# Attention stage: squares and sums of the head outputs taken per tile, a reciprocal in two parts, and constant matmuls in TensorE's pauses

**Trace summary.** How to read it: one execution, slowest core, us unless ns; L and a number is a source line. 1 busy time by engine, 2 the same in 40 slices (tenths; PEclk the granted TensorE clock), 3 DMA queues, 4 the chain that set the end, 5 groups by cost and what they waited for, 6 DMA issues and landing times. The chain is left out here.

```text
span 1141.8 us, 25087 instructions
## 1 busy us (share of the span) xinstructions
PE 803.4 (70%) x8912; PEld 621.0 (54%) x8912; DVE 574.6 (50%) x1909; ACT 369.9 (32%) x955; POOL 604.3 (53%) x594
## 2 busy tenths in 40 slices
PE   4566766631968999947556766633898838989896
PEld 2445655531536666635435644522687736768785
DVE  7543422128635666658543432128455535665552
ACT  2311211104863333332211211104255524325553
POOL 0378888870025666600478888860277730006775
PEclk9756986765979999969756897666999978998999
DMA  9923333356200000003623733356322240052222
GB/s 307 242 52 49 46 46 46 47 76 181 82 0 3 0 0 0 1 1 119 172 52 48 211 49 45 46 88 164 102 66 78 73 104 8 0 148 73 72 76 54
DMA packets 105653, 86.41 MB, mean 76 GB/s; under 512 B 9410, under 2 KB 96708, under 8 KB 104932
## 3 DMA queue, kind: packets, MB, share of 16 engines
q0 software_dynamic: 30816, 34.24, 16.0%
q1 hardware_dynamic: 74756, 51.15, 15.8%
HBM read 48.98 MB, written 36.37 MB: 75 GB/s over the span
## 5 line engine op out<-in xcount | busy, mean ns | idle before, releaser
L896 POOL DMA_INDIRECT sum<-s_y,s_index x128 | 204.1, 1594 | 39.0 <-issue 36.3
L1532 POOL DMA_INDIRECT s_got<-normed,s_source x78 | 77.1, 988 | 174.4 <-DVE s_target L1625 151.2
L875 POOL DMA_INDIRECT s_got<-dispatch,s_index x128 | 127.2, 994 | 52.9 <-issue 38.1
L592 DVE TENSOR_TENSOR s_y<-banks,s_weight 128x512 f32<-128x512 f32 x32 | 22.1, 692 | 154.0 <-POOLq L893 133.7
L1698 ACT ACTIVATE s_h_t<-banks,s_current 128x128 f32<-128x128 f32 x312 | 88.8, 373 | 5.8 <-PE banks L1806 5.5
L1820 PE MATMUL banks<-experts,s_h_t 128*128 x624 | 83.3, 276 | 2.8 <-DVE s_y L1651 2.8
L1806 PE MATMUL banks<-s_xs_t,s_current 128*128 128x128 f32 x624 | 85.0, 281 | 0.0
L1806 PEld LDWEIGHTS banks<-s_xs_t,s_current 128*128 128x128 f32 x624 | 81.7, 202 | 0.2
L1820 PEld LDWEIGHTS banks<-experts,s_h_t 128*128 128x128 f32 x624 | 75.8, 192 | 3.6 <-issue 3.5
L786 PE MATMUL banks<-s_gate_up,s_got_t 128*128 128x128 f32 x256 | 58.5, 400 | 22.0 <-ACT s_got_t L666 22.0
L997 POOL TENSOR_TENSOR s_gates<-s_z,const 128x512 f32<-128x512 f32 x32 | 33.5, 1048 | 76.3 <-DVE s_z L1072 76.3
(11 more groups left out here) (284 smaller groups left out, 1894.8 us busy)
## 6 DMA issues: line engine op xcount, KB each, us to landing
sum<-zeros SPq DMA_DIRECT2D x4, 2048.0 KB, 11.6
dispatch<-s_rows SPq DMA_DIRECT2D x8, 640.0 KB, 12.1
s_gate_up<-in_L_ffn_gate_up SPq DMA_DIRECT2D x2, 2048.0 KB, 11.2
s_down<-in_L_ffn_down SPq DMA_DIRECT2D x4, 1024.0 KB, 17.1
s_rows<-sum SPq DMA_DIRECT2D x8, 512.0 KB, 5.9
s_xn_t<-sum SPq DMA_DIRECT2D x8, 512.0 KB, 6.5
normed<-x_all SPq DMA_DIRECT2D x8, 512.0 KB, 5.4
normed<-s_xn SPq DMA_DIRECT2D x8, 512.0 KB, 6.8
```

What stands on the lines that cost most here:

```text
L875: pool.indirect_dma_start(got[:, step % RING, n % GROUP, :], None, dispatch, bass.IndirectOffsetOnAxis(ap=index[:, n:n + 1], axis=0)).then ...
L896: pool.indirect_dma_start(sums[expert % 2], bass.IndirectOffsetOnAxis(ap=index[:, c:c + 1], axis=0), y[:, step % 2, c % GROUP, :], None, c ...
L1532: pool.indirect_dma_start(got[:, n % XRING, :], None, normed, bass.IndirectOffsetOnAxis(ap=source[:, n:n + 1], axis=0)).then_inc(gathered[ ...
```

**Timings so far.**

| what | value |
|---|---|
| time, median of 3 (lowest, highest) | 1148.01 us (1142.51, 1148.97) |
| profiled execution, its span | 1143.55 us, 1141.8 us |
| TensorE matmul busy over the span | 803.4 us (70%) |
| VectorE, ScalarE, GpSimd busy over the span | 574.6 us, 369.9 us, 604.3 us |
| 380 to 480 us (the tile loop): TensorE busy, granted clock | 94.24 us, 1.00 |
| 320 to 330 us: TensorE busy, granted clock | 2.97 us, 0.76 |
| 330 to 340 us: TensorE busy, granted clock | 8.25 us, 0.50 |
| 495 to 500 us: TensorE busy, granted clock | 0.00 us, 0.59 |
| 500 to 505 us: TensorE busy, granted clock | 0.00 us, 0.50 |

**Task.**

```python
def rmsnorm(x, eps=1e-6):
    return x * jax.lax.rsqrt(jnp.mean(x * x, axis=-1, keepdims=True) + eps)
...
q, k, v = rmsnorm(x @ Wq), rmsnorm(x @ Wk), rmsnorm(x @ Wv)
g = x @ Wg
gt = jax.nn.log_sigmoid(x @ Wgt) / GATE_NORM
...
o, _ = chunk_gate_retention(qr, kr, vr, gtr, CHUNK)   # 16 heads of width 8, chunks of 32
o = rmsnorm(o)                                         # per head
o = o.transpose(0, 2, 1, 3).reshape(b, t, dim)
o = jax.nn.silu(g) * o
return o @ Wo
```

**Change tried.** Each tile's head output is squared by ScalarE at the end of its turn into one of two buffers, and VectorE sums those squares one turn later. The sums go into a table with one row more than there are tiles, since the first turn sums a cleared buffer. After the loop only the last tile's sum is left. The reciprocal of the root is taken for the first 8 tiles before the output groups begin, and for the other 24 tiles after the first two groups are scaled. TensorE runs matmuls on constants, whose result nobody reads, at the stage's start (12), after the projections (24), after the spread of the totals (4) and after the tile loop (14).

```diff
--- before.py
+++ after.py
@@ -122,7 +122,7 @@
         "gate_summed z_ready mid_vector mid_scalar cumulated totalled proj_copied0 proj_copied1 "
         "proj_copied2 proj_copied3 ss_ready0 ss_ready1 qkv_ready decayed_ready left_taken qkt_summed "
         "qkt_ready heads_ready gates_ready decay_summed decay_ready scores_summed probs_ready state_step "
-        "pv_ready carried cross_ready o_summed o_ready o_gated o_squared o_ss_ready o_rooted o_scale "
+        "pv_ready carried cross_ready o_summed o_ready squares_cleared o_gated o_squared o_ss_ready o_rooted o_scale "
         "on_ready ot_summed ot_ready out_summed x_updated",
         ""),
     "top1_moe": (
@@ -936,7 +936,8 @@
         state = s.sbuf("state", [P, 2, CHUNKS, CHUNK])
         o_ss, o_root = (s.sbuf(n, [P, TILES, HEADS]) for n in ("o_ss", "o_root"))
         o_n, o_t = (s.sbuf(n, [P, 2, BANK]) for n in ("o_n", "o_t"))
-        o_squares = s.sbuf("o_squares", [P, TILES, H])
+
+        o_squares, o_sums = s.sbuf("o_squares", [P, 2, H]), s.sbuf("o_sums", [P, TILES + 1, HEADS])
 
         (loaded, xn_ready, xt_summed, xt_ready, proj_summed, squared, gate_summed, z_ready,
          mid_vector, mid_scalar, cumulated, totalled) = s.sems(
@@ -947,14 +948,15 @@
          scores_summed, probs_ready, state_step, pv_ready, carried, cross_ready, o_summed, o_ready) = s.sems(
             "qkv_ready decayed_ready left_taken qkt_summed qkt_ready heads_ready gates_ready decay_summed decay_ready "
             "scores_summed probs_ready state_step pv_ready carried cross_ready o_summed o_ready")
-        (o_gated, o_squared, o_ss_ready, o_rooted, o_scale, on_ready, ot_summed, ot_ready, out_summed, x_updated) = s.sems(
-            "o_gated o_squared o_ss_ready o_rooted o_scale on_ready ot_summed ot_ready out_summed x_updated")
+        (squares_cleared, o_gated, o_squared, o_ss_ready, o_rooted, o_scale, on_ready, ot_summed, ot_ready, out_summed, x_updated) = s.sems(
+            "squares_cleared o_gated o_squared o_ss_ready o_rooted o_scale on_ready ot_summed ot_ready out_summed x_updated")
 
         xt_banks, gate_banks = [m.banks[:, 6 * n, :] for n in range(2)], [m.banks[:, n, :] for n in (5, 7)]
         proj_banks = [m.banks[:, 1 + u, :] for u in range(GROUP)]
         since_bank, to_end_bank = m.banks[:, 0, :], m.banks[:, 1, :]
         totals_bank, spread_bank = m.banks[:, 2, 0:P], m.banks[:, 3, 0:P]
 
+        filler_bank = m.banks[:, 4, :]
         left_banks, cross_banks = m.banks[:, 0:4, 0:CHUNK], m.banks[:, 0:4, CHUNK:2 * CHUNK]
         score_banks, pv_banks = m.banks[:, 0:4, P:2 * P], m.banks[:, 0:4, 2 * P:3 * P]
         decay_banks, qkt_bank, o_bank = [m.banks[:, 4 + n, :] for n in range(2)], m.banks[:, 6, 0:3 * P], m.banks[:, 7, 0:H]
@@ -1124,6 +1126,13 @@
                                             decay[:, u % 2].rearrange("p (r n) i -> p r (n i)", r=BANDS),
                                             ALU.mult).then_inc(probs_ready, 1)
 
+                def summed(t, u):
+
+
+                    nc.vector.tensor_reduce(o_sums[:, bass.ds(t, 1), :].rearrange("p n h -> p (n h)"),
+                                            o_squares[:, u, :].rearrange("p (h d) -> p h d", d=HD), AX,
+                                            ALU.add).then_inc(o_ss_ready, 1)
+
                 def turn(t, b, u):
                     if exists(t + 1, TILES):
                         carried_on(t + 1, 2 * b + (u + 1) // 2, (u + 1) % 2)
@@ -1133,7 +1142,11 @@
                     dve.wait_ge(cross_ready, ONE + t + 1)
                     dve.wait_ge(o_summed, ONE + t + 1)
                     nc.vector.tensor_tensor(qkvg[:, t, 0:H], o_bank, o_cross[:], ALU.add).then_inc(o_ready, 1)
-
+                    dve.wait_ge(o_squared, ONE + t)
+                    summed(t, (u + 1) % 2)
+
+                nc.vector.memset(o_squares[:, 1, :], 0.0).then_inc(squares_cleared, 1)
+                dve.wait_ge(squares_cleared, ONE + 1)
                 for t in range(3):
                     normed(t, t)
                 nc.vector.memset(state[:, 0, 0, :], 0.0)
@@ -1143,15 +1156,13 @@
                 turns(dve, turn, TILES, RING)
 
 
-                for n in range(2):
-                    dve.wait_ge(o_squared, ONE + n + 1)
-                    nc.vector.tensor_reduce(o_ss[:, HALF * n:HALF * n + HALF, :].rearrange("p n h -> p (n h)"),
-                                            o_squares[:, HALF * n:HALF * n + HALF, :].rearrange("p n (h d) -> p (n h) d", d=HD), AX,
-                                            ALU.add).then_inc(o_ss_ready, 1)
-                dve.wait_ge(o_ss_ready, ONE + 2)
-                nc.vector.tensor_scalar(o_ss[:], o_ss[:], 1.0 / HD, RMS_EPS, ALU.mult, ALU.add).then_inc(o_scale, 1)
+                dve.wait_ge(o_squared, ONE + TILES)
+                summed(TILES, (TILES + 1) % 2)
+                dve.wait_ge(o_ss_ready, ONE + TILES + 1)
+                nc.vector.tensor_scalar(o_ss[:], o_sums[:, 1:, :], 1.0 / HD, RMS_EPS, ALU.mult, ALU.add).then_inc(o_scale, 1)
                 dve.wait_ge(o_rooted, ONE + 1)
-                nc.vector.reciprocal(o_ss[:], o_root[:]).then_inc(o_scale, 1)
+
+                nc.vector.reciprocal(o_ss[:, 0:2 * GROUP, :], o_root[:, 0:2 * GROUP, :]).then_inc(o_scale, 1)
                 dve.wait_ge(o_scale, ONE + 2)
                 dve.wait_ge(o_gated, ONE + TILES)
 
@@ -1174,6 +1185,8 @@
 
                 for i in range(2):
                     scaled(i, i)
+                nc.vector.reciprocal(o_ss[:, 2 * GROUP:, :], o_root[:, 2 * GROUP:, :]).then_inc(o_scale, 1)
+                dve.wait_ge(o_scale, ONE + 3)
                 turns(dve, finished, GROUPS)
 
             @block.scalar
@@ -1239,19 +1252,15 @@
                     if exists(t + 2, TILES):
                         transposed_rows(t + 2, u + 2)
                         decays(t + 2, u)
+                    act.wait_ge(o_ready, ONE + t + 1)
+                    act.wait_ge(o_ss_ready, ONE + t)
+                    nc.scalar.activation(o_squares[:, u % 2, :], qkvg[:, t, 0:H], ACT.Square).then_inc(o_squared, 1)
 
                 for t in range(2):
                     transposed_rows(t, t)
                     decays(t, t)
                 turns(act, turn, TILES, RING)
 
-                act.wait_ge(mid_scalar, ONE + 7)
-                act.wait_ge(o_ready, ONE + TILES)
-
-
-                for n in range(2):
-                    nc.scalar.activation(o_squares[:, HALF * n:HALF * n + HALF, :],
-                                         qkvg[:, HALF * n:HALF * n + HALF, 0:H], ACT.Square).then_inc(o_squared, 1)
                 act.wait_ge(o_scale, ONE + 1)
                 nc.scalar.activation(o_root[:], o_ss[:], ACT.Sqrt).then_inc(o_rooted, 1)
 
@@ -1263,6 +1272,13 @@
 
             @block.tensor
             def _(pe):
+
+                def fill(count):
+
+                    for _ in range(count):
+                        nc.tensor.matmul(filler_bank, m.ones_bf[:], m.filler_bf[:], start=True, stop=True)
+
+                fill(12)
                 pe.wait_ge(loaded, ONE + 48)
 
                 def transposed(i, u):
@@ -1290,6 +1306,7 @@
                 turns(pe, projected, GROUPS)
                 for k in range(GROUP):
                     pe.wait_ge(proj_copied[k], ONE + GROUPS)
+                fill(24)
                 pe.wait_ge(mid_vector, ONE + 3)
                 flat = "p t h -> p (t h)"
 
@@ -1305,6 +1322,7 @@
                 pe.wait_ge(mid_vector, ONE + 5 + TILES // TILE_BLOCK)
                 nc.tensor.matmul(spread_bank, m.c("head_spread"), totals[:].rearrange("p n t c -> p (n t c)"),
                                  start=True, stop=True).then_inc(totalled, 1)
+                fill(4)
                 pe.wait_ge(mid_scalar, ONE + 7)
 
                 def carrier(bank):
@@ -1392,6 +1410,8 @@
                 scored(0, 0)
                 turns(pe, turn, TILES, RING)
 
+                fill(14)
+
                 def out_transposed(i, u):
 
                     pe.wait_ge(on_ready, ONE + i + 1)
```

**Effect.** New time over old: 0.986, so faster.

The changed kernel takes 1128.57 us (median of 4, 1127.39 to 1131.08) against 1146.98 us for the kernel before on the same chip. The ratio is 0.986, with a 95% interval of 0.9839 to 0.9882: 1.4% faster. That is 16 us of 1146.98 (13.5 to 18.5 us) by the ratio and 18.4 us by the medians. The predicted 1137 us was on the right side and too cautious. The measured median lies 1.4 us under the range's low end; the ratio applied to the 1148.01 us that the prediction started from gives 1132 us, inside it.

A forecast was written before the change was run, and what follows sets the result against it. The prediction took the attention stage's serial chain after the tile loop, while TensorE stands still, as wholly on the path. It summed 7.8 + 3 + 1 less 1, some 11 us: 1148.0 becomes 1137 us, range 1130 to 1143.

The forecast's parts named there:

- The chain, forecast 7.8 us: After the attention stage's tile loop: the serial work before the first scaled group falls from 11.1 to 3.3 us.
- the second part of the reciprocal: After the loop: the other 2.5 us of the reciprocal run while TensorE transposes, delaying the third scaled group; nothing charged.
- The loop, charged 1 us: Tile loop: added squares and sums should leave the turn at 4.85 us; 0 to 2 us charged for all 32.
- The strongest way to no gain: Tile loop: two new handshakes lengthen each turn by 0.45 us, 14 us over 32 turns, ending at 1151 us; slower: 0.02.
- The constant matmuls at the stage's start, forecast 1 us: Start of the attention stage: constant matmuls were to save 1 us.
- Those in the middle, forecast 2 to 4 us: Pause before the cumulated sums and the loop's preparation: full clock there was to save 2 to 4 us.
- The feared overrun: At half clock, 24 constant matmuls could overrun the middle pause by 4 us, 14 at the end by 1 or 2.
- 3 us net of all four groups: Attention stage: expected net gain of all four groups of constant matmuls together, 3 us.

The follow-up runs named there:

- the first profile of the change: The whole changed kernel against the kernel before, as first profiled: 1131.08 us in the profiled execution, median 1128.57 us, attention stage 240.54 us.
- the second profile: The same changed kernel run again, nothing altered, against the kernel before: 1125.91 us, ratio 0.9852, attention stage 238.63 us.

**Why the prediction was right in direction and short in size.**

The main cause of the measured 1.4% is that the chain of squares, sums, scale, root and reciprocal between the tile loop and the output groups, in which TensorE waited, became shorter. From the last head output to the first update of `x` it fell from 16.22 to 8.41 us. With that part of the change alone, and no constant matmul, the kernel took 1133.05 us against 1141.91 us (ratio 0.9917). The constant matmuls put alone into the kernel before brought 1136.22 us against 1141.91 us (ratio 0.9945).

- **The chain, forecast 7.8 us: right.** The prediction summed one square, one sum, scale, root and a quarter of the reciprocal beside a table load and got 3.3 us instead of 11.1, counted from the end of the last addition; counted so it measured 3.31 instead of 11.06 us. It took the first part of the reciprocal for 0.84 us and it was 0.95; the sum and the scale, 0.72 us, fell beside the table load. The parts up to the first update: with the reciprocal in one piece it came 2.0 us later, so the split brings 2.0 us, and squares and sums per tile up to 5.8 us, of which 0.46 are the clock's (4.41 instead of 4.87 us behind the first scaled group). The prediction charged nothing for the second part of the reciprocal, and that held: the time from the first scaled group to the first update was 4.87 us before and 4.81 us after. Before, VectorE waited in it for output matmuls at half clock (2.04 us right ahead of the update); after, it is filled by VectorE's own second reciprocal (2.55 us).
- **The loop, charged 1 us: nothing was due.** The square (0.31 us) and the sum (0.28 us) fell into waits of their engines. From the first head output to the 28th behind it the loop took 130.54 us before and 130.52 us after; the turns, told as 4.85 us in the prediction, are alternately 4.47 and 4.87 us, with and without them. The strongest way to no gain, 0.45 us more per turn by the new handshakes, did not happen: the sum follows an addition after which VectorE had waited 0.74 us for TensorE anyway.
- **The constant matmuls at the stage's start, forecast 1 us: this term was mis-sized.** They brought 2.5 us (45.0 us to the end of the projections with them, 47.4 us without). TensorE starts the real work 1.1 us later in the stage than before (282.68 less 277.55 us against 280.46 less 276.44 us), but the first transposes take 1.36 us instead of 2.05, and the first group's projections, 8 matmuls that ran mostly at half clock before, 3.68 us instead of 5.51.
- **Those in the middle, forecast 2 to 4 us: right.** From the end of the projections to the first head output it took 23.8 to 25.4 us in six profiles with them and 27.3 and 28.0 us in two without, 3.2 us less by the means. Measured on to the last head output the gain is blurred (167.7 us on average against 171.6 and 168.9 us), because the last three turns took 11.4 to 13.9 us by where the clock fell, in kernels with and without the change. The 4 behind the spread of the totals were never left out alone, so their share of this is open.
- **The feared overrun did not come.** The prediction set aside up to 4 us in case the 24 ran at half clock. They ran at full clock, in 5.34 us, and ended 0.15 us before the work that they bridge to. The 14 at the end ran mostly at half clock in one profile of the change (5.34 us for 14; in the other 2.97 us for the 13 on record) and overran a little: the first transposes began 1.26 us after the first scaling, against 0.74 us without the 14. That too was hidden by VectorE's second part of the reciprocal.
- **The 14 at the end bring nothing.** With them left out, the time to the first update stays 8.41 us, and the kernel took 1130.59 us against 1144.94 us for the kernel before on that chip (ratio 0.9863), the same as the whole change within the intervals.

By sections this adds up to 7.8 + 2.5 + 3.2 = 13.5 us; the two profiles of the whole change show 13.1 and 15.0 us in the stage, with 0.6 us lost and 1.5 us won in the last three turns of the loop (13.61 and 11.54 against 13.04 us before). The ratio says 16 us, 13.5 to 18.5. The 2.5 us between the sections and the ratio's middle were not located. The stages behind varied by 4 us from run to run (608.6 to 612.7 us over all profiles, 611.7 us before), so a share of theirs can't be told from chance, and the kernel before was profiled only once.

So the prediction had the mechanism of each term, and two sizes wrong. The constant matmuls were put at 3 us net of all four groups, and brought 2.5 us at the start and 3.2 us in the middle, since no overrun cost anything. The loop was charged 1 us and cost nothing. The sum adds 1 us more beside the 3 that were already net of all four groups, without a reason; left out, it would have given 9.8 us and 1138 us, further from the measured time. That this 1 us made up for a part of the short term is luck.

**What to carry to other kernels.**

Look after a loop for work on all its results at once, and put it tile by tile at the place in a turn after which its engine already waits: 9.1 us of sums cost nothing there, and the chain behind them lost 5.4 us up to the first scaled group. Split an operation that the next work needs only in part, and put the remainder where its engine would wait for another (the first part took 0.95 of 3.35 us, and 2.0 of 2.4 us were kept). In this kernel matmuls on constants paid where TensorE itself set the pace right after the pause (2.5 and 3.2 us), and paid nothing where another engine did (8.41 us with and without the 14); read that from who waits for TensorE's next matmuls.

**What the runs showed of the hardware.**

The clock does not fall and rise at the same point of the program in each run. With the same 28 constant matmuls in the middle it fell again at different places: at 334 us in the first profile of the change (granted clock 0.81 and 0.76 in the two stretches from 332 to 340 us), in the second only after 339 us, with 0.50 from 340 to 344 us, in the first turns of the loop:

```profile
336.00:340.00 4.00, 1.35 (x92) 0.93 (x99) 2.78 (x5) 0.60 (x1) 2.82 (x3) 0.91 0.00 0
340.00:344.00 4.00, 4.00 (x95) 2.28 (x64) 1.26 (x5) 1.15 (x3) 0.00 (x0) 0.50 0.02 6
```

So the slow stretch is moved rather than removed: the second profile was 1.7 us shorter up to the first state update and 2.9 us longer from there to the first head output (10.1 against 7.3 us). The Trainium skill, in "TensorE: Matmul & The Clock Gate", section "Part 1: The HAM clock gate", says that the chip's activity monitor runs free of the kernel, so that how much work runs slow changes from run to run; the two profiles of one program agree with that, with 45.31 and 44.51 us to the end of the projections and 16.68 and 15.00 us from there to the first state update.

A reciprocal on VectorE took 0.95 us for 128 elements per partition, 2.55 us for 384 and 3.35 us for 512: 6.25 ns for each element more, against 1.04 ns for an element of a sum (0.55 us for 384, 2.28 us for 2048), which is why this operation was worth splitting.
